# The front of a selective scan's first pass: z earlier, softplus by halves, the first drive and the turn of dt*u moved

### Which function is being tuned?

```python
xz = jnp.einsum('bld,ed->ble', x, Win)
u, z = jnp.split(xz, 2, axis=-1)
# uc: causal convolution of u over 4 positions, then silu
x_dbl = jnp.einsum('bld,ed->ble', uc, Wx)
dt = jax.nn.softplus(jnp.einsum('blr,dr->bld', x_dbl[..., :DT_RANK], Wdt) + bdt)
Bv = x_dbl[..., DT_RANK:DT_RANK + D_STATE]
Cv = x_dbl[..., DT_RANK + D_STATE:]
A = -jnp.exp(Alog)
def step(h, ins):
    dt_t, B_t, C_t, u_t = ins
    h = jnp.exp(dt_t[..., None] * A) * h + (dt_t * u_t)[..., None] * B_t[:, None, :]
    return (h, jnp.einsum('bdn,bn->bd', h, C_t))
y = ys + uc * Dp
y = y * silu(z)
```

### Which lines change?

EARLY goes from 16 to 18, which puts the second half of z with its tanh into the last but one expert unit. In pass 0 the two Identity pairs of softplus leave ScalarE: VectorE computes (1 + e) - 1 in one operation a half, and all that follows by halves, each half with its own semaphore. VectorE makes drive 0 ahead of scan 0; GpSimd begins with drive 1. The turn of dt*u and its copies move from the front's slots 27 and 28 to step 0 of the scan. Step 4's drive goes from GpSimd to the turned way. The waits of the other passes are renumbered.

```diff
@@ side_pe
-                elif m in (27, 28):
+                elif m in (27, 28) and cf:
@@ side_act
-                    if cf == 0 and h:
-                        eng.preload_act_table_set("natural_log_exp_and_others")
...
-                elif m in (27, 28):
+                elif m in (27, 28) and cf:
...
-                if m in (17, 18):
-                    h = m - 17
+                if cf == 0 and m == 18:
+                    eng.preload_act_table_set("natural_log_exp_and_others")
+                for h in range(2) if cf == 0 and m == 18 else (m - 17,) if cf and m in (17, 18) else ():
                     eng.wait_ge(f_abs, 2 * cf + h + 1)
                     eng.activation(spe[:, h, :], spl[:, h, :], ACT.Exp, scale=-1.0).then_inc(f_e, 1)
...
-            if cf is not None and m == 19:
+            if cf and m == 19:
                 for h in range(2):
                     eng.wait_ge(f_e, 2 * cf + h + 1)
...
-            if cf is not None and m in (20, 21):
-                h = m - 20
+            for h in (0, 1) if cf == 0 and m == 19 else (m - 20,) if cf and m in (20, 21) else ():
                 eng.wait_ge(f_e, 2 * cf + 2)
                 eng.activation(spl[:, h, :], spe[:, h, :], ACT.Ln, bias=eps[:, 2:3]).then_inc(f_ln, 1)
@@
+        def first_q(eng):
+            for h in range(2):
+                eng.wait_ge(f_e, h + 1)
+                eng.tensor_scalar(spq[:, h, :], spe[:, h, :], 1.0, 1.0, ALU.add, ALU.subtract).then_inc(f_q0, 1)
+        def first_rest(eng):
+            for h in range(2):
+                eng.wait_ge(f_q0, h + 1)
+                eng.tensor_tensor(spq[:, h, :], spe[:, h, :], spq[:, h, :], ALU.subtract).then_inc(f_rest0, 1)
+        def first_steps(eng):
+            eng.wait_ge(f_spv, 2)
+            for h in range(2):
+                eng.wait_ge(f_ln, h + 1)
+                eng.tensor_tensor(spl[:, h, :], spv[:, h, :], spl[:, h, :], ALU.add).then_inc(f_sum0, 1)
+            for h in range(2):
+                eng.wait_ge(f_sum0, h + 1)
+                eng.wait_ge(f_rest0, h + 1)
+                eng.tensor_tensor(dt_[:, 0, h, :], spl[:, h, :], spq[:, h, :], ALU.add).then_inc((f_dt0, f_dt)[h], 1)
+                eng.wait_ge((f_dt0, f_dt)[h], 1)
+                eng.tensor_tensor(dtu[:, 0, h, :], uc[:, 0, h, :], dt_[:, 0, h, :], ALU.mult)\
+                   .then_inc((f_dtu0, f_dtu)[h], 1)
+                eng.wait_ge((f_dtu0, f_dtu)[h], 1)
+                eng.memset(firsts(dt_[:, 0, :, :], 0)[:, h, :], FAR).then_inc((f_far0, f_far)[h], 1)
+        def turn_first(eng):
+            eng.wait_ge(f_dtu, 1)
+            for q in range(2):
+                eng.wait_ge((f_z, f_part)[q], (2, 3)[q])
+                for b in range(2):
+                    for h in range(2):
+                        at = b * DI + h * 128
+                        mm = eng.transpose(PS[:, YB[q], at:at + 128],
+                                           dtu[:, 0, h, (2 * q + b) * 128:(2 * q + b + 1) * 128], ident)
+                mm.then_inc(f_dt_t, 1)
+        def copy_first(eng):
+            for q in range(2):
+                eng.wait_ge(f_dt_t, q + 1)
+                eng.activation(dtuT[:, 2 * q:2 * q + 2, :], PS[:, YB[q], :].rearrange("p (b i) -> p b i", i=DI),
+                               ACT.Copy).then_inc(f_dT, 1)
@@ side_dve
-                if cf == 0:
-                    steps(eng, m, cf)
@@
-        PER_UNIT, EARLY = 3, 16
+        PER_UNIT, EARLY = 3, 18
@@ moe_dve
-                if j == last[1]:
-                    done(1)
-                moe_side(side_dve, eng, j)
+                if j < last[1]:
+                    moe_side(side_dve, eng, j)
+            side_dve(eng, 18, -1)
+            done(1)
+            first_q(eng)
+            first_rest(eng)
+            first_steps(eng)
@@
-        turned = [g for g in range(6, ALL) if g % 2 == 0]
+        turned = [g for g in range(4, ALL) if g % 2 == 0]
@@
+        def drives_done(eng, n):
+            if n == 1:
+                eng.wait_ge(s_first, 1)
+            elif n > 1:
+                eng.wait_ge(s_dbu, n - 1)
@@ fetch
-                        pos(eng, s_dbu, i - BROWS + 1)
+                        drives_done(eng, i - BROWS + 1)
@@ tensor
+                    if g == 0:
+                        turn_first(eng)
                     side_pe(eng, m, c)
@@ scalar
-                        eng.wait_ge(f_far, c + 1)
+                        eng.wait_ge(*((f_far0, 1) if g + h == 0 else (f_far, c + 1)))
...
+                    if g == 0:
+                        copy_first(eng)
                     if g + 3 in turned:
                         scale_b(g + 3)
@@ gpsimd
-                drive(0)
                 drive(1)
@@ vector
+                eng.wait_ge(b_in[0], 16)
+                eng.tensor_tensor(dBu[0], dtu[:, 0, :, :], Brow[:, 0, :].unsqueeze(1).to_broadcast([128, 2, HALF]),
+                                  ALU.mult).then_inc(s_first, 1)
                 for g in range(ALL):
                     c, m = divmod(g, NS)
                     scan(g)
```

More of the change, by code:

```diff
@@ L274, in build @@
         f_rest, f_max = sem("front_rest"), sem("front_max")
+        f_q0, f_rest0, f_sum0, f_dt0, f_dtu0, f_far0 = (
+            sem("front_first_" + n) for n in ("q", "rest", "sum", "dt", "dtu", "far"))
         f_bt, f_bT, f_dt_t, f_dT = (sem("front_" + n) for n in ("b_turned", "b_tokens", "dtu_turned", "dtu_tokens"))
@@ L347, in side_pe @@
                         pos(eng, k_rstd, 2 * (cf - 2))
-                        eng.wait_ge(f_dT, 2 * cf)
+                        pos(eng, f_dT, 2 * cf if cf > 1 else 0)
                         eng.wait_ge(m_in if d else m_rev, 2)
@@ L509, in side_act @@
                 eng.preload_act_table_set("exp_and_others")
-            if cf is not None and m == 19:
+            if cf and m == 19:
                 for h in range(2):
                     eng.wait_ge(f_e, 2 * cf + h + 1)
-                    pos(eng, f_dt, cf)
+                    eng.wait_ge(f_dt, cf)
                     eng.activation(spq[:, h, :], spe[:, h, :], ACT.Identity, bias=eps[:, 2:3]).then_inc(f_q, 1)
                 for h in range(2):
-                    eng.wait_ge(f_q, 4 * cf + h + 1)
+                    eng.wait_ge(f_q, 4 * (cf - 1) + h + 1)
                     eng.activation(spq[:, h, :], spq[:, h, :], ACT.Identity, scale=-1.0, bias=eps[:, 2:3])\
                        .then_inc(f_q, 1)
-            if cf is not None and m in (20, 21):
-                h = m - 20
+            for h in (0, 1) if cf == 0 and m == 19 else (m - 20,) if cf and m in (20, 21) else ():
                 eng.wait_ge(f_e, 2 * cf + 2)
@@ L547, in steps @@
             if m == 22:
-                eng.wait_ge(f_q, 4 * cf + 4)
+                eng.wait_ge(f_q, 4 * cf)
                 eng.tensor_tensor(spq[:, :, :], spe[:, :, :], spq[:, :, :], ALU.add).then_inc(f_rest, 1)
@@ L554, in steps @@
             elif m == 24:
-                eng.wait_ge(f_max, cf + 1)
-                eng.wait_ge(f_rest, cf + 1)
+                eng.wait_ge(f_max, cf)
+                eng.wait_ge(f_rest, cf)
                 eng.tensor_tensor(dt_[:, par, :, :], spl[:, :, :], spq[:, :, :], ALU.add).then_inc(f_dt, 1)
@@ L951, in build @@
         s_edge, s_carry, s_dr = sem("scan_edge"), sem("scan_carry"), sem("scan_drive")
+        s_first = sem("scan_first_drive")
         s_st, s_tu = sem("scan_staged"), sem("scan_turned")
@@ L966, in drive_done @@
             else:
-                eng.wait_ge(s_dbu, driven.index(g) + 1)
+                drives_done(eng, driven.index(g) + 1)
+        def drives_done(eng, n):
[3 more added lines that the diff above has]
+                eng.wait_ge(s_dbu, n - 1)
         def flat(ap):
@@ L1138, in add_y @@
                         eng.wait_ge(f_z, 2 * c + 2)
+                        if c == 0:
+                            eng.wait_ge(f_dT, 2)
                     product_done(eng, g)
@@ L1230, in scale_b @@
                         eng.wait_ge(m_rev, 2)
-                    if n < 2:
+                    if n < 2 or j == 0:
                         eng.wait_ge(f_dT, 2 * c + 2)
```

### What does the profiler show before the change?

The page is one execution under the profiler, slowest core; times in us unless marked ns, Lnnn a source line. Parts: engine busy times, 40 slices in busy tenths (PEclk is TensorE's granted clock), DMA queues, the critical chain, the costliest instruction groups (busy, mean ns, idle before and its releaser), DMA issues. The chain is left out here.

```text
span 778.0 us, 15264 instructions
## 1 busy us (share of the span) xinstructions
PE 628.4 (81%) x5408; PEld 491.7 (63%) x5408; DVE 585.2 (75%) x1534; ACT 452.1 (58%) x1120; POOL 437.7 (56%) x369
## 2 busy tenths in 40 slices
PE   7998478867788878778777787989999999998664
PEld 4333145555555655556666776979888888887553
DVE  4432499989999899998898998435676666667666
ACT  2424687997799997996987882343333333333211
POOL 0660499998899999999898983000203113030323
PEclk9999699989999999999898899555555555555555
DMA  9001133313233223332222320000000000000000
GB/s 370 41 0 48 41 112 115 119 54 95 96 101 109 76 88 95 98 99 81 69 85 78 123 82 1 2 3 2 2 2 5 5 3 5 2 5 2 5 5 8
DMA packets 21995, 45.39 MB, mean 58 GB/s; under 512 B 2464, under 2 KB 3616, under 8 KB 21536
## 3 DMA queue, kind: packets, MB, share of 16 engines
q1 hardware_dynamic: 21920, 44.42, 17.4%
HBM read 43.36 MB, written 1.05 MB: 57 GB/s over the span
## 5 line engine op out<-in xcount | busy, mean ns | idle before, releaser
L1144 PE MATMUL PS<-cf,hC 128*128 128x128 f32 x1024 | 147.4, 291 | 22.1 <-POOL hC L1297 14.5
L1144 PEld LDWEIGHTS PS<-cf,hC 128*128 128x128 f32 x1024 | 124.7, 151 | 53.2 <-POOL hC L1297 25.2
L1297 POOL TENSOR_TENSOR hC<-p,Crow 128x1024 f32<-128x1024 f32 x46 | 108.7, 2365 | 22.6 <-DVE p L1338 22.6
L1083 PE MATMUL PS<-hp,Wh 128*128 128x8 f16 x2540 | 92.9, 170 | 29.6 <-DVE hp L1794 28.1
L1338 DVE TENSOR_TENSOR_SCAN p<-PS,mid 128x1024 f32<-128x1024 f32 x45 | 102.8, 2286 | 17.3 <-ACT PS L1221 11.7
L1083 PEld LDWEIGHTS PS<-hp,Wh 128*128 128x128 bf16 x2540 | 85.5, 106 | 46.8 <-DVE hp L1794 43.8
L1267 POOL TENSOR_TENSOR mid<-dtu,Brow 128x1024 f32<-128x1024 f32 x45 | 106.3, 2365 | 11.6 <-DVE dtu L560 11.2
L1758 ACT ACTIVATE gt<-PS 128x32 f32<-128x32 f32 x128 | 25.2, 197 | 143.5 <-PE PS L1083 135.6
L1221 ACT ACTIVATE PS<-dt,Aneg 128x512 f32<-128x512 f32 x134 | 86.8, 682 | 20.3 <-DVE p L1338 13.2
L1338 DVE TENSOR_TENSOR_SCAN p<-mid,PS 128x1024 f32<-128x1024 f32 x41 | 93.1, 2271 | 2.2 <-PE PS L1173 1.6
L1236 ACT ACTIVATE p<-dtuT,p 128x256 f32<-128x256 f32 x184 | 79.5, 498 | 0.0
(11 more groups left out here) (326 smaller groups left out, 1311.1 us busy)
## 6 DMA issues: line engine op xcount, KB each, us to landing
Crow<-rows_bc SPq DMA_DIRECT2D x68, 256.0 KB, 3.3
Brow<-rows_bc SPq DMA_DIRECT2D x67, 256.0 KB, 3.3
p<-pack SPq DMA_DIRECT2D x1, 4133.0 KB, 16.4
cb<-conb SPq DMA_DIRECT2D x1, 1184.0 KB, 18.8
p<-pack SPq DMA_DIRECT2D x1, 1024.0 KB, 7.2
p<-pack SPq DMA_DIRECT2D x1, 528.5 KB, 4.1
rows_bc<-dtr SPq DMA_DIRECT2D x4, 128.0 KB, 3.1
y<-res SPq DMA_DIRECT2D x8, 64.0 KB, 1.6
```

Source lines behind the costliest of these rows:

```text
L1083: mm = eng.matmul(into(g), Wh3[:, i, g * 128:(g + 1) * 128], hp[:, (t - 1) % 2, part, :], start=False, stop=True, skip_group_check=True)
L1144: mm = eng.matmul(PS[:, YB[q], at:at + 128], hC[g % RING][:, h, (2 * q + b) * 128:(2 * q + b + 1) * 128], ident, start=(n == 0 and at == 0 ...
L1297: eng.tensor_tensor(hC[g % RING], hst[g % RING], Crow[:, j % CROWS, :].unsqueeze(1).to_broadcast([128, 2, HALF]), ALU.mult)\
```

### How long did it take before?

| what | value |
|---|---|
| median of 3 runs | 779.48 us (778.28 to 781.06) |
| profiled execution: time, span | 779.99 us, 778.0 us |
| last expert's gelu ends (ScalarE) | 73.44 us |
| second half of z on TensorE | 75.17 to 76.20 us |
| first and second Exp of softplus (ScalarE) | 78.14 to 79.29 us |
| second Ln (ScalarE) | 83.46 to 84.17 us |
| dt*u (VectorE) | 86.72 to 87.95 us |
| drives 0 and 1 (GpSimd) | 88.03 to 92.68 us |
| second copy of the turned dt*u (ScalarE) | 90.96 to 91.56 us |
| scan 0 starts (VectorE) | 92.78 us |

### What was expected?

Pass 0's front before scan 0 was taken as the bound, then VectorE's pace. Scan 0 7.8 us earlier, drive 2 5.4, plus part of drive 4's 2.35, gave 5.5 to 7.5, likely 6.5: 773.0 us, range 770.8 to 775.8.

### What happened to the run time?

The edit saved 0.96% of the run time.

The changed kernel took 772.20 us (median of 5 runs, 772.12 to 774.27) against 779.48 us (5 runs, 778.12 to 781.06): a ratio of 0.9904, with a 95% interval of 0.9883 to 0.9924, so 7.3 us or 0.9% faster between the medians. The profiled execution took 774.27 us with a span of 772.5 us, one of the two longer of the five; before it was 779.99 and 778.0.

What follows compares the result with a forecast made beforehand.

Steps and rivals of the forecast that it cites:

- The front: Pass 0 before scan 0: Lns end near 78.3, VectorE's half operations near 83.6, scan 0 starts about 85.0, 7.8 us earlier.
- The named way to no gain: VectorE's ten half operations: at whole-operation cost they take 12.3 us instead of 6.3, time near 779; slower 0.02.
- What is given back: Third B row is fetched only after the first drive, so drive 2 starts near 88.5, only 5.4 us earlier.
- nothing downstream waits for a fixed time: Behind scan 0 VectorE sets the pace, so an earlier scan 0 shifts everything behind it; gain 5.5 to 7.5 us.
- a part of the 2.35 us of step 4's drive: GpSimd loses drive 4, about 2.35 us, and VectorE's remaining idle time of 2.9 us can absorb part.

### Why was the prediction right, and where it was not?

The predicted time, 773.0 us in 770.8 to 775.8, held the measured 772.2, and the direction was right. Step by step:

**The front.** Forecast: with the second half of z and the Identity operations of softplus off ScalarE's path the last Ln ends near 78.3 us, VectorE's ten half operations run from 77.1 to 83.6, the drive on VectorE follows, and scan 0 starts at 85.0 instead of 92.78. Measured: 77.87, 76.59 to 83.15, and 84.39. The step is right, 0.6 us too careful. Putting parts back one at a time shows what scan 0 owes to each: 3.53 us later with the copies of the turned dt*u ahead of the decays, 1.78 with the second z half behind the last expert, 1.26 with drive 0 on GpSimd, 0.76 with the Identities on ScalarE.

**The named way to no gain** was that a half operation costs as much as a whole one. It does not: two halves take 1.28 us where one whole took 1.23, a half by itself 0.68 or 0.69, and the ten with their memsets 6.56 us. The Trainium skill's "VectorE: DVE Perf Modes", section on the TRN2 errata, says that an operation from SBUF pays a fixed extra cost each time; the trace agrees, with 0.68 against half of 1.23, which is 0.615.

**What is given back.** Forecast: the third row of B is fetched only behind the first drive, so drive 2 starts near 88.5, 5.4 us earlier than before. Measured: 87.92, 6.00 us earlier. This was the right place to look, and it is where the outcome is decided: the lead, by which a scan starts earlier than before the change, is 8.39 us at scan 0 and shrinks to 5.99 at scan 3, as scans 2 and 3 now wait 1.48 and 1.21 us for GpSimd's drives. With the copies of the turned dt*u put back ahead of the decays, and nothing else, scan 0 came 3.53 us later, but drive 2 stayed at 87.95, the two waits were gone, and scan 3 lost only 0.85 us, scan 16 1.13.

**The main cause** of the 7.3 us is therefore that GpSimd starts its queue of drives and products earlier and has one operation less in it. It begins drive 2 6.00 us earlier, as drive 0, behind which that drive's row of B is fetched, ends at 84.29 instead of 90.37. From drive 2 to drive 9 it works almost without a gap before and after the change, and step 4's drive of 2.36 us is no longer in between. The lines are drive 9 and scan 9, before and after the change:

```profile
117.48 2.37 POOL L1267 TENSOR_TENSOR mid<-dtu,Brow 128x1024 f32<-128x1024 f32 x1
...
119.94 2.29 DVE L1338 TENSOR_TENSOR_SCAN p<-PS,mid 128x1024 f32<-128x1024 f32 x1 [1.19 <-POOL mid L1267]
```

```profile
108.82 2.37 POOL L1327 TENSOR_TENSOR mid<-dtu,Brow 128x1024 f32<-128x1024 f32 x1
...
111.36 2.29 DVE L1397 TENSOR_TENSOR_SCAN p<-PS,mid 128x1024 f32<-128x1024 f32 x1
```

Drive 9 starts 8.66 us earlier; 6.00 and 2.36 make 8.36, and the kernel before also had one wait of 0.39 us for a row of B in between. In the kernel before VectorE waited for GpSimd's drives at scans 7 and 9, 0.59 and 1.19 us; in the changed kernel no scan from 4 to 16 waits for a drive of GpSimd, so the lead grows again, from 5.99 us at scan 3 to 8.58 at scan 9. From there VectorE paces as before and keeps it: 8.60 us at scan 16 and 8.59 at scan 96. With step 4's drive put back alone, drive 9 starts 2.38 us later, scans 7 and 9 wait for GpSimd again, 0.17 and 1.19 us, and the lead falls to 6.30 (2.30 less; against the second trace of the changed kernel, of which below, it is 0.80 less). With early z and the turned step 4 alone, on the kernel before, the time is 5.5 us less than before on the same chip, where the whole change took 7.4 off, and the lead is 5.37, of which drive 2 has 2.90: most of the gain comes from these two parts.

**The step that failed** is "nothing downstream waits for a fixed time", with the 5.5 to 7.5 us read from it: 5.4 us at drive 2 and a part of the 2.35 us of step 4's drive, a fixed gain that the scans carry to the end, with no term for TensorE's clock. In the profiled execution, the first trace, the lead at scan 16 was larger than that, 8.60 us, as all of step 4's drive came back and not a part; in a second trace, of another execution of the same program, it was 7.10. TensorE's turn of step 4's drive, which is new there, took 1.04 us at a granted clock of 1.00 (2.4 GHz; 0.50 is 1.2 GHz) over 96 to 100 us, and 1.91 at a mean of 0.64, and in the second case scan 4 waited 0.89 us for it. Turning that drive takes an operation from GpSimd, and puts TensorE's clock on the scan's path.

Nor did the lead reach the end whole. In the profiled execution it falls from 9.13 us at scan 120 to 7.49 at scan 124, as an operation of VectorE just ahead of scan 124 waits 2.02 us for TensorE, which ran at 0.50 from 457.8 to 461.0 us; in the second trace it ran at 1.00 there, and the wait was 0.39 us, as in the kernel before:

```profile
461.33 0.22 DVE L1103 TENSOR_TENSOR x<-x,PS 128x64 f32<-128x64 f32 x1 [2.02 <-PE PS L1097]
```

```profile
461.65 0.22 DVE L1103 TENSOR_TENSOR x<-x,PS 128x64 f32<-128x64 f32 x1 [0.39 <-PE PS L1097]
```

At the end of the span 5.5 us are left (778.0 less 772.5). In the second execution 7.18 at scan 127 becomes 6.9 at the end (778.0 less 771.1). So in the profiled execution a lead larger than forecast was cut by a cost that was not forecast, and that the middle of the forecast, 6.5 us, lies so near the measured 7.3 is partly luck. The executions of 772.1 to 772.2 us, which make the median, were not traced; how their gain divides is not shown.

What stays open: how much of the 7.3 us belongs to the copies, to drive 0 on VectorE and to the Identities each. At scan 3, ahead of the turn of step 4, putting them back cost 0.85, 1.41 and 0.69 us, and the second half of z 1.99; the two traces of the changed kernel differ by 0.08 us there. At scan 16 the first three are worth 1.13, 1.94 and 0.81 us against the first trace of the changed kernel, and, against the second, less than nothing, 0.44 and less than nothing; these prices change as much as the 1.50 us by which the two traces differ. The halves against whole operations were not tried by themselves, and neither was the earlier table load without the earlier z.

### What carries over to other kernels?

Where a pipeline starts, look for the engine whose queue runs without a gap between the start and the steady state, and for the steps at which others wait for it: here the gain was the shift of that queue's start plus what was taken out of it, and not what the first consumer's own wait lost; 3.5 us off the first scan's wait were worth about 1, and one operation of 2.36 us less in that queue 2.3 us of lead against one trace and 0.8 against the other. When work moves to an engine with a changing clock, price it at both levels that its rows show; the turn of step 4 cost 1.04 or 1.91 us. And trace the changed program twice before a part's share is read to better than what the two traces differ by.

### What did the runs show of the hardware?

**GpSimd was held up by VectorE.** When VectorE's drive 0 began at 83.07 (two inputs from SBUF, 1.22 us), GpSimd's drive 1, begun at 83.11, took 3.39 us; in five other traces with drive 0 on VectorE it took 3.39 or 3.40 as well. With drive 0 alone put back on GpSimd, the two drives took 4.66 us together, 2.33 each; VectorE was idle beside the first and ran scan 0, which has one input in PSUM and one in SBUF, beside the second. So the move of drive 0 cost drive 1 about 1.05 us, which stayed hidden: drive 1 ended at 86.50, just ahead of scan 1 at 86.60. The Trainium skill's "SBUF — State Buffer", section "Who interferes with whom", says that a VectorE instruction with two SBUF inputs contends with a GpSimd instruction that reads SBUF; the trace agrees.

**TensorE's clock differs between executions of one program.** In the changed kernel's first trace TensorE was busy 4.90 us of the 8.00 from 84 to 92, at a mean granted clock of 0.68; then it was 0.57 from 92 to 96 and 1.00 from 96 to 100 (1.00 is 2.4 GHz, 0.5 is 1.2 GHz, and a mean between them is a stretch with both). In the second trace the three clocks were 0.71, 0.51 and 0.64, and the turn of step 4 took 1.91 us instead of 1.04. The Trainium skill's "TensorE: Matmul & The Clock Gate", Part 1, says that a gate halves the clock by how busy the engine has been, and that the same kernel can meet the switch at different points; the two executions above agree.

The clock shows in the last third too. Windows of 30 us from about the start of the last product on VectorE, of the kernel before, the changed kernel, and its second execution (the first number behind the POOL column is the granted clock):

```profile
480.20:510.20 30.00, 27.81 (x361) 26.02 (x359) 14.53 (x97) 9.85 (x44) 0.12 (x1) 0.61 0.01 1
```

```profile
472.60:502.60 30.00, 28.74 (x334) 26.97 (x333) 13.55 (x90) 8.77 (x40) 0.12 (x1) 0.50 0.00 1
```

```profile
472.90:502.90 30.00, 28.26 (x355) 26.52 (x354) 14.46 (x97) 9.63 (x43) 0.12 (x1) 0.56 0.01 2
```

From scan 127 to the end of the span these three took 300.2, 302.2 and 300.5 us. With the Identities back on ScalarE, where the clock in the same stretch was 0.50, it was 303.5 us, so the 776.54 us of that execution are not the Identities' price alone; what made it 1.3 us longer than the changed kernel's at the same clock is open. The changed kernel's five runs fall in two groups, 772.12 to 772.20 at a mean clock of 0.781 and 774.15 to 774.27 at 0.765.
